# A two-layer graph attention kernel: W0 first on the queue of x, later slots for the flag and the maximum, the last three tiles of layer 1 by halves of the heads

**Profile.** The page is one execution under the profiler, slowest core; times in us unless marked ns, Lnnn a source line. Parts: engine busy times, 40 slices in busy tenths (PEclk is TensorE's granted clock), DMA queues, the critical chain, the costliest instruction groups (busy, mean ns, idle before and its releaser), DMA issues.

```text
span 620.3 us, 9631 instructions; the slowest of 8 cores (615.0 to 620.3 us)
## 1 busy us (share of the span) xinstructions
PE 587.4 (95%) x3558; PEld 199.9 (32%) x3558; DVE 566.9 (91%) x867; ACT 437.7 (71%) x949; POOL 3.0 (0%) x7
## 2 busy tenths in 40 slices
PE   1699999999999889998999999999999999999997
PEld 1524423224223322422322233332232233332325
DVE  4699887987989799999999999999999999999955
ACT  1879879788867667854858867864966888776514
POOL 0000000000000000000000000000000000000001
PEclk9989999999999999999999999999999999999999
DMA  8999999999999953000003000000000000000000
GB/s 239 289 341 280 335 345 347 305 343 344 319 335 344 337 207 136 2 1 2 1 1 136 2 1 1 1 1 2 0 1 1 2 0 1 2 1 1 2 1 12
DMA packets 11765, 77.84 MB, mean 125 GB/s; under 512 B 2137, under 2 KB 2169, under 8 KB 3138
## 3 DMA queue, kind: packets, MB, share of 16 engines
q1 hardware_dynamic: 11474, 77.15, 37.3%
q10 hardware_dynamic: 240, 0.03, 0.0%
HBM read 76.88 MB, written 0.29 MB: 124 GB/s over the span
## 4 chain that ended last, share of the span: by engine, by line
PE 60%; DMA 24%; DVE 8%; ACT 5%; issue 3%; SPq 0%; ACTq 0%; DVEq 0%
PE ps L1512 34%; DMA raw<-in_adj 22%; PE ps L1519 17%; PE ps L1317 3%; ACT pos L381 3%; DVE T L1000 2%; PE ps L1557 2%; DMA a0s<-in_a 2%; DVE T L869 2%; PE ps L1327 1%; ACT bt L478 1%; DVE stat L784 1%; DVE T0s L1000 0%; ACT wh L428 0%; PE ps L1570 0%
## 5 line engine op out<-in xcount | busy, mean ns | idle before, releaser
L1000 DVE SCALAR_TENSOR_TENSOR T<-R,th,M 128x512 f32<-128x512 f32 x336 | 227.0, 745 | 0.3 <-ACT M L622 0.3
L869 DVE SCALAR_TENSOR_TENSOR T<-r,th,pos 128x1024 f32<-128x1024 f32 x128 | 158.0, 1278 | 12.2 <-PE ps L1327 5.8
L632 ACT ACTIVATE Ws<-h,bt 128x64 f32<-128x64 f32 x512 | 131.7, 337 | 52.1 <-PE ps L1519 28.8
L1512 PE MATMUL ps<-T,Ws 128*64 128x512 f32 x672 | 151.3, 596 | 0.1
L381 ACT ACTIVATE pos<-raw 128x2048 bf16<-128x2048 int32 x64 | 121.0, 1908 | 29.4 <-DMA raw<-in_adj 29.2
L1317 PE MATMUL ps<-T,wh 128*64 128x512 f32 x512 | 121.6, 608 | 5.7 <-DVE T L869 5.7
L1000 DVE SCALAR_TENSOR_TENSOR T0s<-R,th,M 128x512 f32<-128x512 f32 x176 | 120.2, 745 | 3.3 <-PE ps L1519 3.3
L1519 PE MATMUL ps<-T,bt 128*32 128x512 f32 x672 | 80.0, 596 | 2.2 <-DVE T L1000 2.2
L1512 PE MATMUL ps<-T0s,Ws 128*64 128x512 f32 x352 | 80.3, 597 | 0.0
L1512 PEld LDWEIGHTS ps<-T,Ws 128*64 128x64 f32 x672 | 46.0, 137 | 100.5 <-issue 93.8
L622 ACT ACTIVATE M<-Mt,onesF 128x512 bf16<-128x512 bf16 x64 | 46.3, 724 | 34.4 <-DVE T L1000 21.4
(11 more groups left out here) (219 smaller groups left out, 294.0 us busy)
## 6 DMA issues: line engine op xcount, KB each, us to landing
raw<-in_adj SPq DMA_DIRECT2D x64, 1024.0 KB, 19.1
R<-row_scores SPq DMA_DIRECT2D x3, 2048.0 KB, 7.3
r<-layer_row_scores SPq DMA_DIRECT2D x3, 512.0 KB, 22.4
xs<-in_x SPq DMA_DIRECT2D x2, 512.0 KB, 6.5
A0s<-in_qkv SPq DMA_DIRECT2D x1, 390.0 KB
bt<-in_a SPq DMA_DIRECT2D x1, 256.0 KB
row_scores<-sT SPq DMA_DIRECT2D x1, 144.0 KB
bt<-in_Pw SPq DMA_DIRECT2D x1, 128.0 KB
```

The source lines that it names most:

```text
L632: w = nc.scalar.activation(Ws[:, u, h, :], h0[:, jt, :], ACT.Copy, scale=dd[:, jt, S * H + h:S * H + h + 1])
L869: nc.vector.scalar_tensor_tensor(out=T0[:, num % TS, :], in0=r0[:, p % 2, :], scalar=th0[:, jt:jt + 1], in1=pos[:, (p * NG1 + jt // UJ) % ...
L1000: p = nc.vector.scalar_tensor_tensor(out=T[u][:, h, :], in0=R[g % 2][:, h, :], scalar=th[:, jt, S * H + h:S * H + h + 1], in1=M[:, u, :], ...
L1512: last = nc.tensor.matmul(ps[p0:p0 + F, 3 * Q + hh // 2, :], Ws[:, u, h, :], T[u][:, h, :], start=(jt == j0), stop=(jt == j1 - 1))
```

**Old kernel.**

| what | value |
|---|---|
| median of 3 runs | 624.75 us |
| the profiled execution's own time | 622.15 us |
| its span on the slowest core (7) | 620.3 us |
| spans of the 8 cores | 615.0 to 620.3 us |
| TensorE busy | 587.4 us (95%) |
| VectorE busy | 566.9 us (91%) |
| ScalarE busy | 437.7 us (71%) |
| GpSimd busy | 3.0 us |
| HBM read | 76.88 MB, nearly all before 218 us |

**Task.**

```python
# x: 4096 x 64, adj: 4096 x 4096 int32
h = relu(layernorm(x))
Wh = h @ W                                            # layer 0: one head
e = leaky((Wh @ a_src)[:, None] + (Wh @ a_dst)[None, :], 0.2)
x = x + elu(softmax(where(adj > 0, e, -9e15), axis=1) @ Wh)

h = relu(layernorm(x))                                # layer 1: 8 heads of 64
Q, K, V = h @ Qw + Qb, h @ Kw + Kb, h @ Vw + Vb
S1, S2 = scores of Q and of K with a, per edge class and head
e = S1[row, class] + S2[column, class]                # class = clip(adj, 0, 7)
attn = softmax(where(adj >= 0, leaky(e, 0.2), 0), axis=1)
x = x + (attn @ V per head) @ Pw + Pb
```

**Modification.** Three parts. The loads of W0 and a0 go from ScalarE's queue to the head of SyncE's, in front of x, and only the halves of w0b that no load writes are cleared. The steps on VectorE and TensorE for the flag and for the first maximum of layer 1 stand at later tiles of layer 0 (and one layer norm step at 28 in place of 27, with the three behind it at 29). In layer 1 the last three tiles are done for heads 0 to 3 first and then for heads 4 to 7, with the closing steps of the first half between tiles of the second; GpSimd scales heads 0 to 3 and then 4 to 5, ScalarE only heads 6 and 7.

```diff
-    OLD_P = 5
+    OLD_P = (4, 6)
...
+            for t in range(2):
+                sp.dma_start(w0b[t * F:(t + 1) * F, t, 0:F], W0).then_inc(ld_w0, 16)
+            sp.dma_start(a0s[:, :], a0).then_inc(ld_w0, 16)
             sp.dma_start(xs[:, 0:NT // 2, :], x[:, 0:NT // 2, :]).then_inc(ld_x[0], 16)
...
-            act.wait_ge(zeroed, 1)
-            for t in range(2):
-                act.dma_start(w0b[t * F:(t + 1) * F, t, 0:F], W0).then_inc(ld_w0, 16)
-            act.dma_start(a0s[:, :], a0).then_inc(ld_w0, 16)
...
-                for b in (2, 5):
-                    evacuate(last_seg, b)
-                for b in (0, 1):
-                    evacuate(last_seg, b)
-                factors(last_seg)
-                for b in (3, 4):
-                    evacuate(last_seg, b)
+                for Q in range(NQ):
+                    for jt in range(NT - US, NT):
+                        if Q > 0 or jt > NT - US:
+                            stage(n - 1, jt, range(4 * Q, 4 * Q + 4))
+                for Q in range(NQ):
+                    for b in (2, 0, 1):
+                        evacuate(last_seg, 3 * Q + b)
+                    factors(last_seg + Q, Q)
...
-                    if p == NP - 1 and jt == 18:
+                    if p == NP - 1 and jt == 20:
                         dve.wait_ge(t_sb, EARLY)
...
-                    if p == NP - 1 and jt == 22:
+                    if p == NP - 1 and jt == 24:
                         dve.wait_ge(bmE_tr, 1)
...
-                    if p == NP - 1 and jt == 23:
+                    if p == NP - 1 and jt == 25:
                         link.after_all()
...
-                    if p == 2 and jt == 12:
+                    if p == 2 and jt == 22:
                         dve.wait_ge(sq_made, NG)
...
-                    if p == NP - 1 and jq == 6:
+                    if p == NP - 1 and jq == 7:
                         pe.wait_ge(bmE_in, 1)
...
-                    if p == NP - 1 and jq == 8:
+                    if p == NP - 1 and jq == 9:
                         pe.wait_ge(bmE_rep, 1)
...
-                    for jt in range(j0, j1):
+                    for jt in range(j0, j1 if g < last_seg else j1 - US):
...
+                for Q in range(NQ):
+                    for jt in range(NT - US, NT):
+                        probs(last_seg, jt, range(4 * Q, 4 * Q + 4))
...
+                for jt in range(NT - US, NT):
+                    products(last_seg, jt, 0)
+                products(last_seg, NT - US, 1)
+                last_dens(0)
+                products(last_seg, NT - US + 1, 1)
+                last_values(0)
+                last_values(1)
+                products(last_seg, NT - US + 2, 1)
+                last_dens(1)
                 pe.wait_ge(old_p, 1)
-                for h in range(OLD_P):
+                for h in range(OLD_P[0]):
                     total(h)
-                for h in range(OLD_P, H):
-                    pe.wait_ge(old_s, (h - OLD_P + 1) * IB)
+                last_values(2)
+                last_values(3)
+                pe.wait_ge(old_p, 2)
+                for h in range(*OLD_P):
+                    total(h)
+                for h in range(OLD_P[1], H):
+                    pe.wait_ge(old_s, (h - OLD_P[1] + 1) * IB)
                     last = total(h)
                 last.then_inc(total_ps, 1)
```

More of the change, by code:

```diff
@@ L269, in both_paths, with turn @@
                 program(list(range(KC)) + [-1])
+        def turn(n, num, Q):
+            first = n * NT - US
+            return num * NQ + Q + 1 if num < first else first * NQ + Q * US + num - first + 1
         def segments(kvals):
@@ L359, in program @@
                 pool.wait_ge(merged, 4 * (len(segs) - 2))
[L360 to L364, removed]
+                for Q, (h0, h1) in enumerate(((0, OLD_P[0]), OLD_P)):
+                    pool.wait_ge(fab_made, Q + 1)
+                    nc.gpsimd.tensor_tensor(
+                        O[:, :, h0:h1, :], O[:, :, h0:h1, :],
+                        fab[:, 0, :].rearrange("p (b h) -> p b h", h=H)[:, :, h0:h1].unsqueeze(3)
+                        .to_broadcast([P, IB, h1 - h0, F]), ALU.mult).then_inc(old_p, 1)
             both_paths(pool, program)
@@ L638, in evacuate @@
                     if g == last_seg and b % 3 == 2:
-                        act.wait_ge(den_done, 1)
+                        act.wait_ge(den_done, b // 3 + 1)
+                    elif g == last_seg:
+                        act.wait_ge(pe_quad, (n * NT - US) * NQ + b // 3 + 1)
                     else:
@@ L679, in old_sums, with factors @@
                     w.then_inc(old_scaled, 1)
-                def factors(g):
+                def factors(g, *halves):
                     act.wait_ge(ab_arg, g)
-                    nc.scalar.activation(ab[:, :, :], abarg[:, :, :], ACT.Exp).then_inc(ab_done, 1)
+                    heads = slice(4 * halves[0], 4 * halves[0] + 4) if halves else slice(0, H)
+                    dst, src = (a[:, :, :].rearrange("p m (b h) -> p m b h", h=H)[:, :, :, heads] for a in (ab, abarg))
+                    nc.scalar.activation(dst, src, ACT.Exp).then_inc(ab_done, 1)
                 def wrap_up(jt):
@@ L718, in program @@
                         if S > 0 or jt > 0:
-                            stage(S, jt)
+                            if g < last_seg or jt < NT - US:
+                                stage(S, jt)
+                            elif jt == NT - US:
+                                stage(S, jt, range(4))
                             if jt + 2 < NT:
@@ L738, in program @@
                             rows(g + 1, half * H // 2, (half + 1) * H // 2)
-                for b in (2, 5):
-                    evacuate(last_seg, b)
-                for b in (0, 1):
-                    evacuate(last_seg, b)
-                factors(last_seg)
-                for b in (3, 4):
-                    evacuate(last_seg, b)
-                act.wait_ge(fab_made, 1)
+                for Q in range(NQ):
[6 more added lines that the diff above has]
+                    factors(last_seg + Q, Q)
+                act.wait_ge(fab_made, 2)
                 act.wait_ge(merged, 4 * (last_seg - 1))
-                for h in range(OLD_P, H):
+                for h in range(OLD_P[1], H):
                     for b in range(IB):
@@ L807, in ln_step @@
                         .then_inc(ln_done, 1)
-            nc.vector.memset(w0b[:, :, :], 0.0).then_inc(zeroed, 1)
+            for t in range(2):
+                nc.vector.memset(w0b[t * F:(t + 1) * F, 1 - t, :], 0.0).then_inc(zeroed, 1)
             for a, value in ((sa[:, :, :], 0.0), (sbm[:, :, :], 0.0), (cb[:, :], 0.0), (Wb[:, :, :], 0.0),
@@ L919, in _ @@
             ELU_AT = {19: 0, 24: 1}
-            LN_AT = {24: (0,), 25: (1,), 27: (2,), 28: (3, 4, 5), 29: (6, 7, 8), 30: (9, 10, 11, 12, 13, 14), 31: (15,)}
+            LN_AT = {24: (0,), 25: (1,), 28: (2,), 29: (3, 4, 5, 6, 7, 8), 30: (9, 10, 11, 12, 13, 14), 31: (15,)}
             for p in range(NP):
@@ L953, in _ @@
                             .then_inc(bmE_in, 1)
-                    if p == NP - 1 and jt == 22:
+                    if p == NP - 1 and jt == 24:
                         dve.wait_ge(bmE_tr, 1)
                         link.mark(nc.vector.tensor_reduce(bm8E[:, :], ps[0:H, 5, 0:P], AX.X, ALU.max))
-                    if p == NP - 1 and jt == 23:
+                    if p == NP - 1 and jt == 25:
                         link.after_all()
                         nc.vector.tensor_copy(bmrepE[:, :], bm8E[:, :].to_broadcast([H, P])).then_inc(bmE_rep, 1)
-                    if p == NP - 1 and jt == 28:
+                    if p == NP - 1 and jt == 29:
                         dve.wait_ge(bmE_ps, 1)
@@ L971, in _ @@
                             .then_inc(flag_in, 1)
-                    if p == 2 and jt == 28:
+                    if p == 3 and jt == 3:
                         dve.wait_ge(flag_tr, 1)
                         link.mark(nc.vector.tensor_reduce(flagcol[:, 0:1], ps[0:1, 5, 0:P], AX.X, ALU.max))
-                    if p == 2 and jt == 29:
+                    if p == 3 and jt == 4:
                         link.after_all()
@@ L978, in _ @@
                             .then_inc(flag_sum, 1)
-                    if p == 2 and jt == 30:
+                    if p == 3 and jt == 5:
                         dve.wait_ge(flag_sum, 1)
@@ L1144, in program @@
                         probs(g, jt)
+                for Q in range(NQ):
+                    for jt in range(NT - US, NT):
+                        probs(last_seg, jt, range(4 * Q, 4 * Q + 4))
                 dve.wait_ge(merged, 4 * (last_seg - 1))
[L1148 to L1180, removed]
+                for Q in range(NQ):
+                    heads = slice(4 * Q, 4 * Q + 4)
+                    def by_block(a):
+                        return a.rearrange("p (b h) -> p b h", h=H)[:, :, heads]
```

(101 more changed lines are left out.)

**Forecast.** The adjacency stream was taken to bound layer 0 behind the layer norm, TensorE the tail. Start zero, middle 0.3 us saved, tail 1.4 us lost: about 1 us slower, yet 624.6 us, no change, was predicted, range 620.8 to 627.6.

**After the run.** The edit cost 0.58% of the run time.

The kernel after takes 627.55 us, the median of 8 runs (626.91 to 628.19), against 624.14 us for 8 runs of the kernel before. The ratio is 1.0058, with a 95% interval of 1.0045 to 1.0071: 3.4 us slower. The profiled execution took 627.87 us, with spans from 622.4 to 626.0 us; the page is that of core 3.

What follows compares the result with a forecast made beforehand.

Steps and rivals of the forecast that it cites:

- 0.3 us saved: End of layer 0: TensorE waits 1.85 us for the replicated maximum; moving its steps two slots later saves 0.3 us.
- zero, give or take 1.5 us: Start: sum of the earlier layer norm chain and the later x and adjacency stream, zero within 1.5 us.
- The gain of the layer norm's chain: Start: with W0 and a0 on x's queue, the layer norm's chain ends three to four us earlier.
- The stream's delay: Start: x and the adjacency stream are issued behind three more descriptors, about 1.5 us later.
- The forecast's bound: Layer 0: the adjacency stream bounds the stage behind the layer norm, so earlier casts win back at most idle DMA shares.
- the idle shares of the DMA engines: Start: DMA busy 0.83, then 0.95 of 15 us stretches; 0.75 us winnable in the second, perhaps as much in the third.
- The flag under the stream: Layer 0: the flag's wait lies under the adjacency stream; no time was counted for moving it.
- 1.4 us was forecast: Tail, bound by TensorE: splitting the last tiles by halves costs 1.4 us more net.
- 1.9 us and half a us: Tail: two projections, 1.9 us, move before the last products; the chain behind them takes 7.4 us against 7.85.
- The changes of tile shape: Tail: some changes of tile shape on TensorE cost about 0.5 us.
- the stream's dips were starvation: Start: if the adjacency stream's dips were starvation, the start may give more than allowed; no size given.

**Why the prediction missed.**

The main cause of the slowdown is the move of the first maximum's steps to later places at the end of layer 0: alone it makes the kernel 1.9 us slower (ratio 1.0031, 1.0020 to 1.0042), of 3.4 us in all (ratio 1.0058). With TensorE's steps alone moved the cost is 0 to 0.9 us (ratio 1.0015, the medians level), so by these numbers at least half of it comes with VectorE's steps, which now stand behind the ELU's addition at tile 24 (VectorE's steps were not moved alone, and the layer norm steps beside them moved with them). W0 and a0 in front of x cost 1.2 us alone (1.0018), the tail by halves 0.3 us (1.0005, not clear of zero on the slowest core, but 0.9 us in the mean span of all cores) and the later flag 0.3 us (1.0004, not clear of zero). The four add up to the measured 0.58%. Their mean spans add up to 4.0 us, and the mean span of the kernel after, 624.05 us, is 3.9 us above that of the kernel before. So no interplay is needed.

- **The end of layer 0: 0.3 us saved was forecast, 1.9 us lost was measured.** This is the step that failed. The forecast put two tiles of VectorE against one step of TensorE and took the ELU and a layer norm step between them for work that fills the time. What counts is that the ELU's addition waits for an exponential that ScalarE makes only behind a cast, which waits for the adjacency to land. In the kernel before this wait does not show, because VectorE reaches tile 24 late: on the slowest core it has waited 1.11 us for the scores, and its addition starts at 226.07 us with the exponential made at 222.70 us. With the reduction two tiles later VectorE no longer waits for the scores, runs ahead, and waits 0.95 to 2.2 us for the exponential, with the maximum now behind it; TensorE's wait for the copy goes from 1.9 to 4.4 us (4.0 us in the whole change). With only TensorE's steps moved, and VectorE's copy left ahead of the addition, that wait is 0.7 us.
- **The forecast had no term for the clock.** After the longer wait TensorE's granted clock stands at 0.5 (1.2 GHz) for 3 to 7 us on all eight cores, with the maximum's steps moved alone and in the whole change; in the kernel before it does so on two of eight cores, for 3 us. Eight matmuls that take 1.94 us at full clock take 3.68 us there, and VectorE waits 2.7 to 3.9 us for them, where it waited at most 0.6 us. This is part of the 1.9 us; no run shows how large a part.
- **Later places for TensorE's steps alone gain nothing.** With them alone moved the kernel is not faster (ratio 1.0015, 1.0001 to 1.0029; medians level; mean span 0.5 us more). TensorE waits 1.1 us less for the copy, but VectorE then waits about 2 us for the later scores. Layer 1 starts 1.5 us nearer to layer 0's last cast, and its tiles up to tile 60 take 1.8 us more: a wait taken from one engine comes back on the other.
- **The start: zero, give or take 1.5 us, was forecast; 1.2 us lost was measured, inside that.** Two terms were mis-sized. The gain of the layer norm's chain was put at three to four us; it was 0.6 us (first probabilities at 28.2 us in place of 28.8), as x itself landed 3.0 us later, not 1.5. The stream's delay was put at 1.5 us; its first load is issued 2.0 us later, and the first 15 us moved 206 GB/s in place of 250, which is 0.66 MB, or 2.0 us at the 336 GB/s of the stream. With the same loads behind x the adjacency is issued as late, but x is not, 241 GB/s are moved, the first probabilities come at 25.2 us, and the kernel is 1.1 us faster than before. So the late issue of the stream by itself is not what costs. Which of the two that differ, x's landing and the bytes of the first 15 us, makes the 2.2 us between the two orders was not told apart; as the chain with W0 in front ends no later than before, the loss against the kernel before points to the bytes, but that is argued and not shown. The forecast's bound fits: a chain 3.6 us earlier gave 1.1 us, where the idle shares of the DMA engines were to allow 0.75 us and perhaps as much again.
- **The flag under the stream** was forecast as no effect; measured was 1.0004, and a wait of 2.6 to 4.5 us on VectorE disappeared without gain.
- **The tail: 1.4 us was forecast; the stretch itself is 1.56 us longer** (31.97 us in place of 30.41, on every core), by 2.3 us more up to the end of the products and 0.7 us less behind them, nearly as reckoned (1.9 us and half a us). The changes of tile shape, put at 0.5 us without a row for them, are what is left of the 2.3 us when the moved projections and transposes (1.5 us net) are taken off: 0.7 us. In the whole time of the kernel with that part alone it shows as 0.3 us (-0.4 to 1.0), in the mean span of the cores as 0.9 us; where the rest goes stays open.
- **From the terms to the number.** The terms (0 at the start, 0.3 us saved, 1.4 us lost) added up to 1.1 us slower, and the forecast then took 624.6 us, no change, on the hope that the stream's dips were starvation. Without that step it would have stood on the right side. The measured 627.55 us lies just inside the range, whose upper end is 627.6 us, but by losses at the end of layer 0 that the forecast did not have: that is luck.

The Trainium skill, in "DMA: Bandwidth & Descriptors", section "Anatomy of one DMA — SWDGE (gpsimd) path", gives a DMA a fixed cost of about 2.0 us, most of it in the completion, measured on GpSimd's path. This case agrees in size on SyncE's queue: a0's load is issued at 1.98 us, its issue ends at 2.56 us, and TensorE is released at 4.74 us, for half a kilobyte.

At each change between the values' tiles of 64 columns and the weights' of 32, the next weight load starts 0.97 us behind the last one and not 0.43 us (602.00 and 602.97 us in the tail of after, against 601.57 and 602.00). The Trainium skill, in "TensorEngine Tiling (Array Packing)", section "Key Properties", says that switching the mode drains TensorE. The trace agrees in that the step is 0.54 us longer at the change; the draining itself it does not show. Splitting tiles into halves adds such changes to the tail.

**What to carry to other kernels.**

Before a small step is moved on an in-order engine, read which waits stand between the old and the new place, those too that are zero in this trace: one that is zero because the engine arrives late becomes real as soon as the engine arrives earlier. A wait of TensorE that grows can cost more than its own length: look at the granted clock behind it. Small loads that unblock a short side chain belong beside or behind the large load that the main chain needs, not in front of it. And when the terms of an estimate add up to slower, the sum is the forecast.

**What the runs showed of the hardware.**

Three loads (two of 16 KB, one of half a kilobyte) in front of the two halves of x (512 KB each) delayed the landing of the first half by 3.0 us in the median core (9.0 us in place of 5.9), although x is issued only 1.9 us later; behind x they did not delay it measurably (6.2 us) and still landed 3.7 us earlier (8.2 us in place of 11.8, medians) than from ScalarE's queue, where they were issued at 1.04 to 2.86 us beside the running stream. The load of a0 from ScalarE's queue took 10.8 us in the chain of the kernel before.

```profile
2.26 10.79 DMA a0s<-in_a
```

TensorE's granted clock fell to 0.5 in or just behind a wait of 3.5 to 4.7 us on 16 cores of 16 (both kernels with VectorE's steps moved), and behind one of 1.5 to 1.9 us on some cores only (two of eight in the kernel before); with a wait of 0.6 to 1.8 us, TensorE's steps alone moved, on none of eight.

A third thing was not expected: the same kernel's last cast of layer 0 starts anywhere from 220.4 to 223.1 us on the eight cores of one execution, so that layer 0's effects of 1 to 2 us could be settled only by timed runs and not by comparing two traces.
